# Row scores of two cross-attention layers in groups of four heads, on row tiles of the systolic array

## The chip, the cores and the metric

One NeuronCore of a Trainium2 chip runs the whole program. The metric is the time of one execution on the device in microseconds (us), the median over several runs. Engines are named as the profile names them: PE is the matrix engine (PEld its weight loads), ACT the scalar engine, DVE the vector engine, POOL the engine for general work, SP the engine that here issues every DMA.

## The reference, cut to what matters

A batch of 32 sequences of 112 tokens and 256 channels goes through two cross-attention layers against a context of 375 rows. Each layer has 16 heads; the head size is 16 in layer 0 and 64 in layer 1.

```python
# layer 0 (weights made ternary by bit_quant; layer norm)   # layer 1 (RMS norm, no scale on the scores)
q = layer_norm(x) @ bit_quant(Wq).T + bq                      # q = rms_norm(x) @ wq
k = context @ bit_quant(Wk).T + bk                            # k = context @ wk
v = context @ bit_quant(Wv).T + bv                            # v = context @ wv
scores = einsum('bqhd,bkhd->bhqk', q, k) * SCALE
out = einsum('bhqk,bkhd->bqhd', softmax(scores), v)
x = x + out @ bit_quant(Wo).T + bo                            # x = x + out @ wo
```

The softmax subtracts a number near the row's maximum from each score before the exponential. Any number near it does, as it cancels in the quotient; only overflow is to be avoided. So the maximum may come from less exact scores than those that are exponentiated.

## The kernel before

**Numbers.** A float32 operand is split into a float16 high part and a float16 remainder ("hi" and "lo"), and a product is made of two or three float16 matmuls. ACT reads a projection out of the accumulator memory (PSUM), DVE or ACT makes the hi part, POOL the lo part.

**Stages.** The loop runs over the 32 batches, and one turn of it (`body`, one function on each engine) works on three at once: the attention of layer 1 of batch b = n - 1, the attention of layer 0 and the projections of layer 1 of batch n, and the projections of layer 0 of batch m = n + 1. The order of every engine's instructions is written out by hand, and engines meet only at semaphores. The transpose of line 503, once a batch, starts at 45.9 us for the first and at 1549.8 us for the last of 32 batches, so a turn takes 48.5 us on average.

**Row scores.** Each batch, layer and head has one matmul of 375 columns whose only use is the row's maximum: `row_scores` (L482 to L491). Layer 0 takes 96 rows (three products of hi and lo parts, from `q0` and `K0`), layer 1 all 128 rows (`qA` and `KA`). They go by turns to the two banks of `mps`; DVE's `row_max` (L1029 to L1032) reduces each to a column of `mx`, and head h waits until the maximum of head h - 2 is taken. PE puts one or two of these matmuls between other tiles, the first 12 heads of layer 1 in one turn (`EARLY`), the last four at the start of the next.

**From maxima to scores.** PE turns `mx` over (`transpose_max0`, L498, into `sps`; `transpose_max1`, L493, into a bank of `proj`), ACT copies it to `mT`, SP's `rows0` or `rows1` puts it by DMA into one more row of `q0` or `qB`, and so the matmuls of `scores` (L505) subtract it. `scores` writes the two banks of `sps` by turns, ACT's `exp` (L833) empties them into six `prob` tiles, and `weigh` (L524) multiplies these with the values on column tiles of the array: 32 columns in layer 0 (L537), 64 in layer 1 (L544). In a turn these are `s0(0..11)` with `w0(0)`, `w0(4)`, `w0(8)`, then `s1(0..11)` with `w1(..)`; `scores(0, 0)` and `scores(0, 1)` of the next batch stand at the end of the turn.

**Projections.** The other tiles (K0, V0, K1, V1, q0, q1, xT, oT, O0, O1, mT1) go through the two banks of `proj` by turns. Which tile has which bank follows from `BODY_TURNS` (L54) by `turn` (L67): a tile waits until the tile two places before it in that list has been read out. A tile of K1 is read out by ACT in three pieces (`key_tile`, L769), O1 by DVE (`second_residual`, L1108).

**The queue of SP.** In a turn SP issues: `rows1`, `load_x`, `gather_queries0` (6 DMAs, after `ql0_ready`, which POOL gives), `gather_keys0` (3 DMAs, after `k_lo[0]`, which POOL gives behind DVE's hi part), `load`, `double_queries1` (4), `rows0`, `copy_kb1` (2), `store`. PE waits for the gathered `q0` and `K0` ahead of the first row scores of layer 0 (L691).

```python
# L491, one head; L616 to L625: where the last four heads of layer 1 stand in PE's order
pe.matmul(mps[0:T, h % 2, 0:S], q, k, start=True, stop=True).then_inc(max_full[layer], 1)
...
rows1(range(EARLY, EARLY + 1), b)
s0(2)
rows1(range(EARLY + 1, EARLY + 2), b)
s0(3)
```

Of the kernel before, what the change touches and what calls it, by code (L numbers as in the profile page):

```python
# [42 lines left out]
P = 128  # L43
# [8 lines left out]
LAYER1 = ("V1.3", "mT1", "V1.4", "V1.5", "oT0", "oT1", "O1")  # L52
# [31 lines left out]
def build(nc, x, ctxT, WqT0, bq, WkT0, bk, WvT0, bv, WoT0, bo, ln_g, ln_b, wq1, wk1, wv1, wo1, norm_w, out):  # L84
# [14 lines left out]
    with ExitStack() as ctx:  # L99
# [38 lines left out]
        q0 = sb("q0", [P, 2, 8, T], F16)  # L138
        kh0 = sb("kh0", [P, KT, S], F16)
# [28 lines left out]
        rec0 = sb("rec0", [P, 2, 2 * T], F32)  # L168
        rcp0 = sb("rcp0", [P, 2, 2 * T], F32)
        on0 = sb("on0", [P, 4, T], F32)  # L170
# [33 lines left out]
        q0_in = sem("q0_in")  # L204
        x_in = [sem(f"x_in{i}") for i in range(2)]
# [50 lines left out]

        def heads1(g):

            return range(4 * g, 4 * g + 4)
# [3 lines left out]
        def _(sp):  # L263
# [89 lines left out]
            def body(b, n, m):  # L353
# [8 lines left out]
                if m is not None:  # L362
                    gather_queries0(m)
                    gather_keys0(m)
# [15 lines left out]
            sp.wait_ge(setup_fill, 1)  # L380
            gather_queries0(0)
# [12 lines left out]
        def _(pe):  # L394
# [87 lines left out]
            def row_scores(layer, h, b):  # L482

                if h >= 2:
                    pe.wait_ge(max_done[layer], b * H + h - 1)
                if layer == 1:
                    pe.wait_ge(k_lo[1], b * H + h + 1)
                    q, k = qA[:, h, :], KA[:, h, :]
                else:
                    q, k = q0[0:96, h % 2, h // 2, :], K0[0:96, h // 2, :]  # L490
                pe.matmul(mps[0:T, h % 2, 0:S], q, k, start=True, stop=True).then_inc(max_full[layer], 1)  # L491
# [6 lines left out]
            def transpose_max0(b):  # L498

                pe.wait_ge(max_done[0], b * H + H)  # L500
                if b >= 2:
                    pe.wait_ge(exp_done[1], b * 12 - 12)
                pe.transpose(sps[0:H, 0, 0:T], mx[0][0:T, :], ident[0:T, 0:T]).then_inc(max0_turned, 1)
# [55 lines left out]
            def project_out(layer, b, early=(), of=None):  # L559
                bank, full = take(f"O{layer}", b)  # L560
                if layer == 0:
                    pe.wait_ge(ol0_ready, b * 2 + 2)
                    for n, (s, oo) in enumerate((s, oo) for s in range(4) for oo in (oh0, ol0)):
                        mm = pe.matmul(bank[0:T, 0:C], oo[:, s, :], wt0[:, 6 + s, :], start=n == 0, stop=n == 7)
                else:
                    for k in range(8):
                        if k in (3, 6):
                            rows1(early[2 * (k // 6):2 * (k // 6) + 2], of)
                        if k in (0, 4):
                            pe.wait_ge(ol1_ready, b * 2 + k // 4 + 1)  # L570
                        w = slice(C * k, C * k + C)
                        for n, (oo, ww) in enumerate(((oh1, wh1), (oh1, wl1), (ol1, wh1))):
                            mm = pe.matmul(bank[0:T, 0:C], oo[:, k, :], ww[:, 3, w],  # L573
                                           start=k == 0 and n == 0, stop=k == 7 and n == 2)
                mm.then_inc(full, 1)

            def rows1(heads, b):
                if b is not None:
                    for h in heads:
                        row_scores(1, h, b)  # L580

            def rows0(heads, m):
                if m is not None:
                    for h in heads:
                        row_scores(0, h, m)

            def body(b, n, m, parity):
# [6 lines left out]
                def s1(u):  # L594
                    if b is not None:
                        if u == 0:
                            pe.wait_ge(mrow_in[1], b * 32 + 32)
                            pe.wait_ge(qB1_ready, b * 4 + 4)
                            pe.wait_ge(kb1_in, b * 32 + 32)
# [67 lines left out]
                if n is not None:  # L667
                    project_out(0, n)
                s1(9)
                w1(4)  # L670
# [10 lines left out]
                if n is not None:  # L681
                    transpose_x(1, n)
# [681 lines left out]
```

## Time and profile before

| what | value |
|---|---|
| median of 3 runs | 1633.63 us (1632.91 to 1634.18) |
| the profiled execution's own time | 1632.77 us |
| its span, first to last instruction | 1630.7 us |
| granted TensorE clock, mean | 0.99 |
| busy: PE, PEld, DVE, ACT, POOL | 96%, 73%, 64%, 69%, 56% |

The profile is of one execution. A "busy" matmul includes the time in which the next one already runs, since matmuls are pipelined; how long PE is held by one is read from the distance between the starts of two neighbours in the timeline. A number in brackets behind a row is the idle time of the engine before it, with what ended it. The granted clock is at 0.8 and 0.6 in the first two of 40 slices of the span and at 0.9 or more from there on.

### The profile page before, as it was taken

Reading aid. Unit: us, or ns where it says so; the run is one execution under the profiler, and the core shown is the slowest. Engines: PE = TensorE matmul, PEld = TensorE weight load, DVE = VectorE, ACT = ScalarE, POOL = GpSimd, SP = SyncE. Lnnn points to the kernel's source line nnn. Section 1 sums busy time; section 2 is a strip of 40 time slices with the busy share of each in tenths; the row PEclk is TensorE's granted clock in tenths of the full one; section 3 lists DMA queues with packets and bytes.
Section 4 is the critical chain, followed back from the end, with each engine's and each line's share of the span. In section 5 each row is a group of like instructions: output and inputs, shape, how many; then the busy total and the mean of one; then the engine's idle time right before and its main releaser. Section 6 shows DMA issues by size and latency. Waiting matters only on the chain.

```text
span 1630.7 us, 50696 instructions
## 1 busy us (share of the span) xinstructions
PE 1564.1 (96%) x20674; PEld 1184.5 (73%) x20674; DVE 1048.5 (64%) x2621; ACT 1130.9 (69%) x2501; POOL 907.6 (56%) x1007
## 2 busy tenths in 40 slices
PE   2699999999999999999999999999999999999998
PEld 1377777777777777777777777777777777777776
DVE  4666666666666666666666666666666666666653
ACT  2477667777667777667777667777767777767764
POOL 6356565556565556565556565556565555565553
PEclk8699999999999999999999999999999999999999
DMA  4322332232332232332232332332332332332211
GB/s 123 83 51 51 64 57 50 54 59 47 64 58 49 54 63 43 63 63 45 55 65 43 61 63 44 59 62 42 61 63 44 62 58 47 57 63 49 49 24 37
DMA packets 153990, 91.68 MB, mean 56 GB/s; under 512 B 90417, under 2 KB 152993, under 8 KB 153761
## 3 DMA queue, kind: packets, MB, share of 16 engines
q1 hardware_dynamic: 153760, 88.46, 27.7%
q8 instruction: 165, 2.70, 0.7%
q14 instruction: 65, 0.52, 0.1%
HBM read 21.32 MB, written 3.67 MB: 15 GB/s over the span
## 4 chain that ended last, share of the span: by engine, by line
PE 76%; DMA 10%; SPq 3%; ACT 3%; DVE 3%; issue 3%; POOL 2%; POOLq 0%; ACTq 0%; DVEq 0%
PE proj L467 15%; PE proj L453 13%; PE mps L491 11%; DMA K<-kh 9%; PE proj L573 5%; PE proj L479 5%; PE ops L537 5%; PE ops L544 5%; PE sps L515 5%; PE sps L520 4%; PE sps L521 3%; SPq L307 2%; PE proj L418 2%; POOL kl L1229 2%; PE proj L410 1%
## 5 line engine op out<-in xcount | busy, mean ns | idle before, releaser
L1229 POOL TENSOR_TENSOR KA<-k,KA 64x375 f16<-64x375 f32 x512 | 459.8, 898 | 338.1 <-ACT k L781 310.5
L1032 DVE TENSOR_REDUCE mx<-mps 112x1 f32<-112x375 f32 x1024 | 516.1, 543 | 202.6 <-PE mps L491 202.3
L838 ACT ACTIVATE prob<-sps 128x448 f32<-128x448 f32 (+1 forms) x768 | 400.0, 541 | 137.9 <-PE sps L515 83.4
L780 ACT ACTIVATE KA<-proj 64x375 f16<-64x375 f32 x512 | 244.1, 477 | 88.7 <-PE proj L453 85.7
L544 PE MATMUL ops<-V,prob 128*64 128x65 f32 (+3 forms) x6144 | 199.8, 222 | 0.0
L520 PE MATMUL sps<-qA,KA 128*128 128x112 f16 (+1 forms) x1536 | 197.8, 216 | 1.3 <-ACT prob L838 0.7
L521 PE MATMUL sps<-qB,KB 128*128 128x112 f16 (+1 forms) x1536 | 196.1, 215 | 0.0
L544 PEld LDWEIGHTS ops<-V,prob 128*64 128x64 f32 (+3 forms) x6144 | 186.5, 130 | 9.4
L520 PEld LDWEIGHTS sps<-qA,KA 128*128 128x128 f16 (+1 forms) x1536 | 159.8, 110 | 25.2 <-ACT prob L838 7.2
L521 PEld LDWEIGHTS sps<-qB,KB 128*128 128x128 f16 (+1 forms) x1536 | 159.8, 110 | 10.0
L453 PE MATMUL proj<-ctxh,wh 128*128 128x375 f16 x512 | 166.5, 325 | 0.3 <-ACT k L781 0.3
L453 PE MATMUL proj<-ctxl,wh 128*128 128x375 f16 x512 | 165.7, 324 | 0.0
L453 PE MATMUL proj<-ctxh,wl 128*128 128x375 f16 x512 | 165.6, 323 | 0.0
L1229 POOL TENSOR_TENSOR xTl<-xT,xTh 128x224 f16<-128x224 f32 x64 | 39.3, 614 | 216.5 <-DVE xTh L1013 216.4
L491 PE MATMUL mps<-K,q 96*112 96x375 f16 x512 | 130.6, 336 | 22.6 <-DMA K<-kh 20.4
L794 ACT ACTIVATE V<-proj 128x512 f32<-128x512 f32 (+1 forms) x192 | 114.6, 597 | 51.9 <-PE proj L467 45.5
L467 PE MATMUL proj<-wh,ctxh 128*128 128x512 f16 (+1 forms) x384 | 145.8, 380 | 0.6 <-ACT k L781 0.6
L467 PE MATMUL proj<-wl,ctxh 128*128 128x512 f16 (+1 forms) x384 | 145.4, 379 | 0.0
L467 PE MATMUL proj<-wh,ctxl 128*128 128x512 f16 (+1 forms) x384 | 145.4, 379 | 0.0
L1229 POOL TENSOR_TENSOR qB<-q,qh 64x448 f16<-64x448 f32 x128 | 132.1, 1032 | 10.0
L491 PE MATMUL mps<-KA,qA 128*112 128x375 f16 x512 | 135.9, 325 | 1.1 <-DVE mx L1032 0.7
L515 PE MATMUL sps<-q,K 128*128 128x224 f16 (+1 forms) x768 | 133.2, 264 | 2.9 <-DMA q<-mT 2.1
(119 smaller groups left out, 3182.7 us busy)
## 6 DMA issues: line engine op xcount, KB each, us to landing
KB<-KA SPq DMA_DIRECT2D x64, 375.0 KB, 5.5
qA<-qh SPq DMA_DIRECT2D x128, 112.0 KB, 2.5
ctx<-in_ctxT SPq DMA_DIRECT2D x32, 375.0 KB, 5.4
K<-kh SPq DMA_DIRECT2D x64, 187.5 KB, 4.6
K<-kl SPq DMA_DIRECT2D x32, 187.5 KB, 4.5
x<-in_x SPq DMA_DIRECT2D x32, 112.0 KB, 2.1
q<-qh SPq DMA_DIRECT2D x128, 28.0 KB, 1.9
out<-xout SPq DMA_DIRECT2D x32, 112.0 KB, 3.1
```

The source lines that it names most:

```text
L453: mm = pe.matmul(proj[:, i, 0:S], w, c, start=k == 0 and n == 0, stop=k == KT - 1 and n == 2)
L467: mm = pe.matmul(proj[0:rows, i, :], c, w, start=k == 0 and n == 0, stop=k == KT - 1 and n == 2)
L491: pe.matmul(mps[0:T, h % 2, 0:S], q, k, start=True, stop=True).then_inc(max_full[layer], 1)
L515: mm = pe.matmul(sps[0:rows, u % 2, 2 * T * i:2 * T * i + 2 * T], K0[:, 2 * g + i, at:at + rows], q0[:, :, 2 * g + i, :], start=True, stop ...
L520: pe.matmul(o, KA[:, h, at:at + rows], qA[:, h, :], start=True, stop=False)
L521: mm = pe.matmul(o, KB[:, h, at:at + rows], qB[:, h, :], start=False, stop=True)
L544: mm = pe.matmul(ops[t:t + n, g % 2, (D1 + 1) * i:(D1 + 1) * (i + 1)], p[:, T * i + t:T * i + t + n], V1[0:rows, c, h, :], start=c == 0 an ...
L780: nc.scalar.activation(KA[r, 2 * t + half, :], bank[r, 0:S], ACT.Copy)
L794: nc.scalar.activation(V1[0:rows, u // 2, at:at + 8, 0:D1], bank[0:rows, :].rearrange("p (h d) -> p h d", d=D1), ACT.Copy).then_inc(free, 1)
L838: nc.scalar.activation(prob[0:rows, u % NPROB, :], sps[0:rows, u % 2, 0:G], ACT.Exp, scale=SCALE1 if layer else SCALE0).then_inc(exp_done[ ...
L1032: nc.vector.tensor_reduce(mx[layer][0:T, at:at + 1], mps[0:T, h % 2, 0:S], AX.X, ALU.max).then_inc(max_done[layer], 1)
L1229: nc.gpsimd.tensor_tensor(out, a, hi, ALU.subtract).then_inc(done, 1)
```

## The change

Layer 0's row scores now take the hi parts alone, packed so that 32 rows of the array hold two heads; a zero in the other head's 16 rows of the moving side's partner (`QR`, filled with zeros once by POOL) picks one of them. Four heads on the four row tiles form a group, written to four banks (both of `mps` and both of `sps`). Layer 1's row scores also take the hi parts alone, 64 rows each, two row tiles, again in groups of four (the last four heads in two groups of two). DVE reduces four at a time, and the next group waits for all maxima of the group before. Since `sps` is used, `transpose_max0` now writes to a bank of `ops`, and `scores(0, 0)` waits for the twelfth maximum of layer 1.

SP gets 12 more DMAs a turn (`gather_rows0`: 8 for `QR` after `qh0_ready`, 4 for `KR` after `k0_hi`), ahead of `gather_queries0` and `gather_keys0`. PE's wait for `q0` and `K0` moves to `scores(0, 0)`, its wait for `qA` to `s1(0)`. `project_out` is split, O1 into halves with a group of row scores between them. Several tiles change places, on PE, ACT and DVE alike: V0.0 goes ahead of `w1(4)`, V1.2 ahead of `scores(0, 0)`, `transpose_max1` behind V1.4, transposed x of layer 0 one score tile later, and DVE's statistics of x behind all four late maxima.

```diff
-    ["V1.3", "mT1", "V1.4", "xT0", "V1.5"]
-    + ["q0", "K1.0", "K0.0", "K0.1", "O0", "K1.1", "oT0", "xT1", "V0.0"]
-    + ["V0.1", "K1.2", "q1.0", "V0.2", "oT1", "q1.1", "K1.3", "V1.0", "K1.4", "K1.5", "V1.1", "K1.6",
-       "K1.7", "O1", "V1.2"]
+    ["V1.3", "V1.4", "mT1", "xT0", "V1.5"]
+    + ["q0", "K1.0", "K0.0", "K0.1", "O0", "V0.0", "K1.1", "oT0", "xT1"]
+    + ["V0.1", "K1.2", "q1.0", "V0.2", "oT1", "q1.1", "K1.3", "V1.0", "K1.4", "V1.1", "K1.5", "O1", "K1.6", "K1.7", "V1.2"]
...
+            def gather_rows0(n):
+                sp.wait_ge(qh0_ready, n + 1)
+                for q in range(4):
+                    for head in range(2):
+                        at = 32 * q + 16 * head
+                        sp.dma_start(QR[at:at + 16, head, :, :], qh0[64 * head + q:64 * head + 64:4, :, :]
+                                     ).then_inc(qr_in, 16)
+                sp.wait_ge(k0_hi, n * 2 + 2)
+                for q in range(4):
+                    sp.dma_start(KR[32 * q:32 * q + 32, :, :], kh0[q:P:4, :, :]).then_inc(kr_in, 16)
...
+            def rows0(i, b):
+                if b is not None:
+                    t, head = divmod(i, 2)
+                    if i == 0:
+                        pe.wait_ge(qr_in, b * 128 + 128)
+                        pe.wait_ge(kr_in, b * 64 + 64)
+                    else:
+                        pe.wait_ge(max_done[0], b * H + 4 * i)
+                    for q in range(4):
+                        r = slice(32 * q, 32 * q + 32)
+                        pe.matmul(row_bank(q), QR[r, head, t, :], KR[r, t, :], start=True, stop=True,
+                                  tile_position=(32 * q, 0)).then_inc(max_full[0], 1)
+            def rows1(heads, b):
+                last = heads[-1]
+                pe.wait_ge(qh1_ready, b * 2 + 1 + heads[0] // 8)
+                taken(pe, f"K1.{last // 2}", b)
+                if heads[0] > 0:
+                    pe.wait_ge(max_done[1], b * H + heads[0])
+                for h in heads:
+                    r = slice(64 * (h % 2), 64 * (h % 2) + 64)
+                    pe.matmul(row_bank(h % 4 if h < EARLY else h % 2), qh1[r, h // 8, h % 8 // 2, :], KA[r, h, :],
+                              start=True, stop=True, tile_position=(64 * (h % 2), 0)).then_inc(max_full[1], 1)
...
-                rows1(range(EARLY, EARLY + 1), b)
+                late_rows1(EARLY, b)
+                v1(3, 0)
                 s0(2)
-                rows1(range(EARLY + 1, EARLY + 2), b)
+                late_rows1(EARLY + 2, b)
                 s0(3)
-                v1(3, 0)
+                v1(3, 1)
                 s0(4)
-                rows1(range(EARLY + 2, EARLY + 3), b)
-                v1(3, 1)
+                v1(4, 0)
                 s0(5)
-                rows1(range(EARLY + 3, H), b)
                 w0(0)
                 s0(6)
+                v1(4, 1)
                 if b is not None:
                     transpose_max1(b)
-                v1(4, 0)
                 s0(7)
-                v1(4, 1)
                 s0(8)
+                w0(4)
+                s0(9)
                 if m is not None:
                     transpose_x(0, m)
-                s0(9)
-                w0(4)
                 s0(10)
...
-                maxima(1, range(EARLY, 14), b)
+                maxima(1, range(EARLY, H), b)
                 if m is not None:
                     statistics(0, m, 1 - parity)
-                maxima(1, range(14, H), b)
```

PE's order in the second half of a turn is then (before, one or two row scores stood behind nearly every tile):

```python
transpose_x(1, n); value_tile0(1); rows0(0, m); key_tile1(2); queries1(0, n); rows0(1, m)
value_tile0(2); transpose_out(1, b); queries1(1, n); rows0(2, m); key_tile1(3); value_tile1(0)
rows0(3, m); key_tile1(4); value_tile1(1); transpose_max0(m); rows1(range(0, 4), n)
key_tile1(5); project_out1(0, b); rows1(range(4, 8), n); project_out1(1, b); key_tile1(6)
rows1(range(8, EARLY), n); key_tile1(7); value_tile1(2); scores(0, 0, m); scores(0, 1, m)
```

## Rows read from the trace of the kernel before

**Rows 1.** The page: busy time and share of each engine; the last chain by engine.

```profile
PE 1564.1 (96%) x20674; PEld 1184.5 (73%) x20674; DVE 1048.5 (64%) x2621; ACT 1130.9 (69%) x2501; POOL 907.6 (56%) x1007
...
PE 76%; DMA 10%; SPq 3%; ACT 3%; DVE 3%; issue 3%; POOL 2%; POOLq 0%; ACTq 0%; DVEq 0%
```

**Rows 2.** Timeline of PE around layer 0's first row scores: start, us, engine, line, count.

```profile
806.19 0.27 PE L418 MATMUL proj<-wt,ctxl 128*128 128x256 f16 x1
806.89 0.50 PE L491 MATMUL mps<-K,q 96*112 96x375 f16 x2 [0.43 <-DMA K<-kh]
...
854.34 0.41 PE L426 MATMUL proj<-ident,xn 112*128 112x112 f32 x2
854.59 0.28 PE L418 MATMUL proj<-wt,ctxh 128*128 128x256 f16 x1
...
855.33 0.50 PE L491 MATMUL mps<-K,q 96*112 96x375 f16 x2
855.67 0.28 PE L418 MATMUL proj<-wt,ctxh 128*128 128x256 f16 x1
...
856.11 0.32 PE L453 MATMUL proj<-ctxh,wh 128*128 128x375 f16 x1
...
857.06 0.48 PE L491 MATMUL mps<-K,q 96*112 96x375 f16 x2
...
858.57 0.48 PE L491 MATMUL mps<-K,q 96*112 96x375 f16 x2
```

**Rows 3.** Waits of the whole run: us in total, times, longest us.

```profile
PE mps L491 <- DMA K<-kh: 20.4, 26, 7.1
```

**Rows 4.** Timeline of PE: into and out of tiles of 32 columns.

```profile
830.97 0.32 PE L491 MATMUL mps<-KA,qA 128*112 128x375 f16 x1
831.22 0.98 PE L537 MATMUL ops<-prob,V 128*32 128x112 f32 x32
832.14 0.36 PE L515 MATMUL sps<-q,K 128*128 128x224 f16 x2
```

**Rows 5.** Timeline of PE, 831.22 to 831.26 alone: the first four on column tiles.

```profile
831.22 0.30 PE L537 MATMUL ops<-prob,V 128*32 128x112 f32 x4
```

**Rows 6.** Timeline of PE: four untiled float32 matmuls of 112 columns.

```profile
803.13 0.55 PE L556 MATMUL proj<-ident,on 112*128 112x112 f32 x4
```

**Rows 7.** Lines of the whole run: weight loads of 112 and of 16 columns.

```profile
L491 PEld LDWEIGHTS mps<-KA,qA 128*112 128x112 f16 x512 | 64.3, 129 | 28.7 <-DVE mx L1032 7.9 <-DMA qA<-qh 1.0
...
L503 PEld LDWEIGHTS sps<-ident,mx 112*16 112x16 f32 x32 | 2.9, 90 | 4.7 <-DVE mx L1032 1.0
```

**Rows 8.** Timeline of SP's issues in one turn.

```profile
843.01 3.02 SPq L315 DMA_DIRECT2D q<-qh  x4
846.08 1.23 SPq L315 DMA_DIRECT2D q<-ql  x2
848.87 0.57 SPq L307 DMA_DIRECT2D K<-kh  x1
```

**Rows 9.** DMA issues: count, KB each, median us from issue to landing.

```profile
K<-kh SPq DMA_DIRECT2D x64, 187.5 KB, 4.6
...
x<-in_x SPq DMA_DIRECT2D x32, 112.0 KB, 2.1
```

**Rows 10.** Timeline of DVE ahead of the row scores of layer 0.

```profile
853.98 0.83 DVE L1062 CAST oh<-o 128x448 f16<-128x448 f32 x1 [2.57 <-ACT o L843]
...
856.01 0.99 DVE L1032 TENSOR_REDUCE mx<-mps 112x1 f32<-112x375 f32 x2
```

**Rows 11.** Timeline of ACT: a K1 tile read out, then layer 0's exponentials.

```profile
821.61 0.97 ACT L780 ACTIVATE KA<-proj 64x375 f16<-64x375 f32 x2 [0.65 <-PE proj L453]
822.59 0.49 ACT L781 ACTIVATE k<-proj 128x375 f32<-128x375 f32 x1
...
826.82 0.98 ACT L838 ACTIVATE prob<-sps 128x448 f32<-128x448 f32 x2 [2.40 <-PE sps L515]
...
832.64 0.25 ACT L800 ACTIVATE mT<-proj 16x112 f16<-16x112 f32 x1 [0.27 <-PE proj L496]
...
834.13 0.60 ACT L794 ACTIVATE V<-proj 119x512 f32<-119x512 f32 x1
```

More of the change, by code:

```diff
@@ L380, in _ @@
             sp.wait_ge(setup_fill, 1)
+            gather_rows0(0)
             gather_queries0(0)
@@ L557, in transpose_out @@
                 mm.then_inc(full, 1)
[L559 to L574, printed above, removed]
-                mm.then_inc(full, 1)
@@ L577, in rows1, with project_out0 @@
-            def rows1(heads, b):
-                if b is not None:
[L579 to L585, printed above, removed]
+            def project_out0(b):
+                bank, full = take("O0", b)
+                pe.wait_ge(ol0_ready, b * 2 + 2)
+                for n, (s, oo) in enumerate((s, oo) for s in range(4) for oo in (oh0, ol0)):
+                    mm = pe.matmul(bank[0:T, 0:C], oo[:, s, :], wt0[:, 6 + s, :], start=n == 0, stop=n == 7)
+                mm.then_inc(full, 1)
@@ new lines, in project_out1 @@
+            def project_out1(half, b):
+                i, before = turn("O1", b, LAST)
+                if half == 0:
+                    pe.wait_ge(proj_read[i], before)
+                pe.wait_ge(ol1_ready, b * 2 + half + 1)
+                for k in range(4 * half, 4 * half + 4):
+                    w = slice(C * k, C * k + C)
+                    for n, (oo, ww) in enumerate(((oh1, wh1), (oh1, wl1), (ol1, wh1))):
+                        mm = pe.matmul(proj[0:T, i, 0:C], oo[:, k, :], ww[:, 3, w],
+                                       start=k == 0 and n == 0, stop=k == 7 and n == 2)
+                if half == 1:
+                    mm.then_inc(proj_full[i], 1)
@@ L587, in body, with late_rows1 @@
+            def late_rows1(first, b):
+                if b is not None:
+                    rows1(range(first, first + 2), b)
             def body(b, n, m, parity):
@@ L667, in body @@
                 if n is not None:
-                    project_out(0, n)
+                    project_out0(n)
                 s1(9)
+                if m is not None:
+                    value_tile0(0, m, 1 - parity)
                 w1(4)
@@ L703, in body @@
                     queries1(1, n)
-                    rows0(range(6, 8), m)
+                    rows0(2, m)
                     key_tile1(3, n, parity)
-                    rows0(range(8, 10), m)
                     if b is None:
@@ L709, in body @@
                     value_tile1(0, n, parity)
[L710 removed]
+                    rows0(3, m)
                     key_tile1(4, n, parity)
[L712 to L714 removed]
                     value_tile1(1, n, parity)
@@ L745, in _ @@
                 value_tile0(c, 0, 0)
+            for i in range(4):
+                rows0(i, 0)
+            transpose_max0(0)
             pe.wait_ge(q0_in, 96)
             pe.wait_ge(k0_in, 48)
-            rows0(range(H), 0)
-            transpose_max0(0)
             pe.wait_ge(mrow_in[0], 16)
@@ L900, in body @@
                         rsqrt(1, n)
+                    if m is not None and u == 9:
+                        values0(0, m)
                     if b is None and u in (2, 5):
@@ L924, in body @@
                     values1(0, n)
-                    for j in range(4, 6):
-                        key_tile(1, j, 1.0, 0.0, n)
+                    key_tile(1, 4, 1.0, 0.0, n)
                     values1(1, n)
@@ L929, in body @@
                         row_max0(m)
-                    for j in range(6, 8):
+                    for j in range(5, 8):
                         key_tile(1, j, 1.0, 0.0, n)
+                    values1(2, n)
                     if m is not None:
@@ L1173, in body @@
                     x_hi(1, n)
-                maxima(0, range(2), m)
+                maxima(0, range(4), m)
                 if n is None:
@@ L1178, in body @@
                 else:
-                    maxima(0, range(2, 6), m)
+                    maxima(0, range(4, 8), m)
                     queries1_hi(0, n)
```

107 lines of the change are left out of this document (50 added, 57 removed).

## The prediction

> **What bounds the kernel now.** I read the page first: PE is busy 96% of the span, and 76% of the chain that ended last lies on it, 10% on DMA [rows 1]. Then I looked in PE's timeline for gaps between neighbours, since a busy share counts overlapping matmuls twice. There is hardly one: a matmul of 375 columns is followed .16 us later by the next (.33 or .34 per pair of row scores, .95 for the six of a K1 tile) [rows 2]. So PE's stream of starts is the time, and what shortens it pays in full as long as no wait opens. The one regular gap is ahead of the first row scores of layer 0, where PE waits for the gather of `K0`: the neighbours 806.19 and 806.89 are .70 apart, where a V0 matmul holds PE for .11, hence .59; in the next turn .30, as the four V0 matmuls from 854.59 on take .44 like those from 855.67 on, and 855.33 follows [rows 2]. Over the run this wait shows 20.4 us, 7.1 of them at the start [rows 3]; the other 13.3 over 31 turns are .43, and as the row counts from the modelled end of a matmul, some .1 more is lost: I take .50 us a turn.
>
> **Row scores of layer 0.** Removed: 16 matmuls, 8 pairs of .33 [rows 2], 2.61 us a turn. Added: four groups. No row shows row tiles, but column tiles stand in this trace. Four float32 matmuls of 112 columns, untiled, take .55, less the last one's .26 of latency .10 apart [rows 6]; on column tiles four start within .04 [rows 5], and 32 of them take .92 from first start to the next line, that is eight rounds of about .10 and a rest [rows 4]. So four tiles really run at once. Changing to tiles and back costs: the matmul at 830.97 would let the next start at 831.13, which starts at 831.22, so .09 in; .92 less eight rounds of .10 leaves .10 to .12 out [rows 4]. I assume the same for row tiles: .09 in, .02 for four starts, .16 for 375 columns, .10 out, .37 a group. Four groups are 1.47, a saving of 1.14. The bounds: if the four do not overlap, .09 + .64 + .10 = .83 a group, a loss of .18 each; if changing mode cost nothing, .18 and a saving of 1.9 a turn.
>
> The Trainium skill ("TensorE: Matmul & The Clock Gate", "Measured speedup vs the span model") gives 3.07 times for four row tiles of 32 rows and 512 columns, not 4; no row here shows row tiles. By it a group's columns hold PE for .64 / 3.07 = .21 instead of .18, an estimate, and the whole comes out about 4 us later. The same page ("The cost: per-tile semaphore tail") charges some 26 ns for each matmul that counts up a semaphore; all four do here, so a group's maxima would begin up to .08 later, which counts at the two places below where PE waits for them: another 5 us. I leave both out of the sum.
>
> **Row scores of layer 1.** Twelve heads, 12 x .163 = 1.96 [rows 2], become three groups of four on two row tiles: .09 + .01 + two rounds of .16 + .10 = .52 each, 1.55, a saving of .41. The last four (.65) become two groups of two at .09 + .01 + .16 + .10 = .36: a loss of .06. Same bounds as above: .83 and .51 without overlap.
>
> **The gather.** PE now waits for `KR` and `QR`. SP's issues take .6 to .76 each [rows 8]; I take .7. Eight for `QR` can start at `qh0_ready`, which is POOL's `ql` (about .6) and a little more ahead of 843.01, so at 842.3, and end at 847.9. The four for `KR` follow; DVE's `kh0` is done by then, as POOL's `kl`, which comes after it, is done at 848.87 [rows 8]. They end at 850.7, and with 48 KB each they land within the 2.1 of a 112 KB load (against 4.6 for `K0`) [rows 9]: 852.8, over 2 us before PE comes (855.03). The .50 goes. Behind these twelve stand `gather_queries0`, `gather_keys0` and the next context: 8.4 us later. `K0` then lands near 862; its reader `scores(0, 0)` is at the turn's end, ten us on. Should SP's issues cost twice that, the cover of 2 us is gone and the old wait is back.
>
> Sum so far: 1.14 + .41 - .06 + .50 = 1.99 us a turn.
>
> **What is late next.** I follow the new order on PE, DVE and ACT.
> *rows0(1)* waits for all four maxima of the group before. DVE reaches the first maxima 1.67 after xT1 (854.34 to 856.01), held by ACT's copy of oT0 and by `normalise1` [rows 2, 10]; nothing in the change makes that sooner. Two maxima take .99 [rows 10], four 2.0: done at 3.67. PE has xT1 .25 (854.34 to 854.59), V0.1 .44, the group .37, K1.2 .95 and q1.0 1.18 (857.06 + .33 to 858.57) [rows 2], 3.19, and .09 in: it waits .40. The groups after it have 2.2 to 2.7 us of other tiles each, DVE's four maxima and its casts fit, and I cost them at nothing; that cover is thin, a tenth or two.
> *V1.2* has K1.6's bank. ACT's three pieces take .97 + .49 = 1.46 [rows 11] and begin .2 after K1.6; PE has a group and K1.7, .52 + .95: it waits .18.
> *The second late group* waits for the two maxima of the first: .36 + .99 and a little, 1.41 after its start; PE has .27 of its own, half of V1.3 (.65, three matmuls of 512 columns, an estimate from .16 per 375) and s0(2) (.19, two of 224 columns by the same measure), and .09: it waits .22. Behind it DVE's statistics come later, and ACT's `rsqrt`, which stands before exp(4), with them.
> *mT1* moves behind V1.4. ACT then has V1.4 (.60) and mT (.25) [rows 11] between exp(6) and exp(7), while PE has only s0(7), s0(8) and then `w0(4)`, which needs exp(7); exp(0, 10), behind the transposed x, is needed by `s1(0)`. An exponential takes .44 in a pair [rows 11]. I get waits of .1 at s0(8), .1 in `w0(4)` and .1 at `s1(0)`: .30. The row of maxima reaches `qB` .1 or .2 before `s1(0)`; it was 1.3 us further off.
> Together 1.10. They can be nothing, if PE's drains for the change of mode fall into them and DVE comes sooner; or about double, as each moves what follows.
>
> **The sum.** 1.99 - 1.10 = .89 a turn, 31 turns, 27.6 us. At the start PE waits 7.1 for `K0` [rows 3]; `KR` comes about 1 us sooner (three more issues, but no wait for POOL's `ql`, and a DMA shorter by 2.5). The profiled execution took 1632.8 (1630.7 of span and 2.1 around it); 1632.8 - 28.6 = 1604. The median of the runs is .9 above it: I say 1605. With half or one and a half of the waits, 1588 to 1622.
>
> **Rivals.**
> *The row tiles do not overlap* (slower). Place: the starts within a group, d apart. I took .007 (.02 for three). Each further .01 costs .01 x (4 groups x 3 + 5 groups x 1) = .17 a turn, so from d = .06 the kernel is slower. At d = .16, one after the other, the groups cost 4 x .46 + 3 x .31 + 2 x .15 = 3.07 more, and PE, later, waits .6 less: .89 - 2.47 = -1.58 a turn, 1632.8 + 49 - 1 = 1681. Against it: rows 4 to 6, for columns; for it: no row of row tiles.
> *Weight loads one after the other.* A load of 112 columns is recorded at 129 ns, one of 16 at 90 [rows 7], .04 for 96 columns, .047 for 112. If each tile waits for its own load, d = .04 (taken down from .047): .89 - .56 = .33, 1622. For it: the loads of a group can't hide behind a matmul that must drain first. Against: on column tiles the four start within .04 altogether [rows 5].
> *The waits are double*, 2.2: PE is then bound by ACT between exp(6) and `s1(0)`, by DVE after xT1: 1.99 - 2.2 = -.2, 1638.
> *No new wait opens*: 1.99 x 31 + 1, 1570. For it: DVE and ACT are busy 64% and 69% [rows 1]; against: the waits are local, and each comes out of a row.
>
> **Chances.** The forecast .52, double waits .12, loads one after the other .14, no wait .12, no overlap .10. The range 1575 to 1650 leaves out the last and half of the one before it. Within .2% of the old time, 3.3 us, is about what a measurement can't tell from no change: .06. Faster: nearly all of the first, third and fourth, .72. Slower: no overlap, most of double waits, a little of the rest, .22.
>
> **What would show it.** Right: in a group of layer 0 four starts within .05, the next tile about .28 after the first; no wait for a DMA ahead of `rows0(0)`; PE waiting for DVE ahead of `rows0(1)` (.4) and the second late group (.2); ACT's releases ahead of `w0(4)` and `s1(0)`. A turn of 47.6 instead of 48.5. Wrong: four starts .16 apart (the first rival) or .04 (the second); `QR` or `KR` landing after PE has come; waits ahead of every group, which would make DVE the bound of that stretch; or a turn under 47.

## The result

| | before | after |
|---|---|---|
| median of 4 runs each, us | 1633.28 (1632.91 to 1634.18) | 1620.78 (1619.04 to 1622.46) |
| ratio, with its 95% interval | | .9923 (.9905 to .9940) |
| profiled execution, its span, us | 1632.77, 1630.7 | 1622.46, 1620.7 |
| a steady turn, mean of 27, us | 48.70 | 48.37 |

The kernel is .8% faster, by 12.5 us in the medians; 28.6 had been forecast. A turn is measured here from one transpose of layer 0's maxima on PE to the next, over the middle of the run (48.5 in the prediction was an average with its ends). A turn lost .33 us, not .89.

The page of after, first its head, then the last chain by engine, against [rows 1]:

```profile
span 1620.7 us, 50827 instructions
PE 1535.3 (95%) x20674; PEld 1097.1 (68%) x20674; DVE 1042.0 (64%) x2621; ACT 1114.7 (69%) x2501; POOL 897.4 (55%) x1008
...
PE 80%; DVE 8%; ACT 6%; issue 2%; POOL 2%; DMA 1%; SPq 1%; POOLq 0%; ACTq 0%; DVEq 0%
```

DMA's share of the chain falls from 10% to 1%: the wait for the gather is gone. But DVE and ACT rise from 3% each to 8% and 6%: what PE no longer owes to DMA it owes to them now. PE's records shrink by 29 us while the span shrinks by 10, so the stream has gained gaps.

Waits of after (us in total, times, longest us); the wait of [rows 3] has become the third row:

```profile
ACT small L842 <- DVE small L1019: 68.9, 63, 3.1
...
PEld proj L501 <- POOL xTl L1259: 26.9, 32, 4.4
...
PE mps L515 <- DMA KR<-kh: 5.6, 1, 5.6
...
PE sps L559 <- DMA qB<-mT: 3.9, 6, 1.3
```

`KR` is waited for once, at the start. The other three rows come back below: the `rsqrt` of layer norm behind DVE's statistics (68.9 us; 56.2 before), q1 behind POOL, s1(0) behind the row of maxima. SP's queue in one turn, as in [rows 8], shows why:

```profile
739.97 5.87 SPq L317 DMA_DIRECT2D QR<-qh  x8
745.88 2.50 SPq L321 DMA_DIRECT2D KR<-kh  x4
748.43 3.08 SPq L335 DMA_DIRECT2D q<-qh  x4
```

Twelve issues take 8.4 us, as forecast. The last `KR` is issued at 748.4 and lands some 2.0 later (the median of that DMA), at 750.4; PE comes at 753.27. The cover is 2.9 us.

PE's timeline of after around the first two groups of layer 0, the place of [rows 2]:

```profile
753.06 0.27 PE L440 MATMUL proj<-wt,ctxl 128*128 128x256 f16 x1
753.27 0.36 PE L515 MATMUL mps<-KR,QR 32*112 32x375 f16 x2
753.27 0.37 PE L515 MATMUL sps<-KR,QR 32*112 32x375 f16 x2
753.59 0.33 PE L475 MATMUL proj<-ctxh,wh 128*128 128x375 f16 x1
...
754.40 0.32 PE L475 MATMUL proj<-ctxh,wl 128*128 128x375 f16 x1
755.04 0.22 PE L501 MATMUL proj<-xTh,wh 128*128 128x112 f16 x1 [0.32 <-POOL xTl L1259]
...
756.18 0.21 PE L501 MATMUL proj<-xTh,wl 128*128 128x112 f16 x1
756.32 0.36 PE L515 MATMUL mps<-KR,QR 32*112 32x375 f16 x2
756.33 0.37 PE L515 MATMUL sps<-KR,QR 32*112 32x375 f16 x2
756.62 0.32 PE L440 MATMUL proj<-wt,ctxh 128*119 128x256 f16 x1
```

Four matmuls start within .01 and the next tile .30 to .33 after the first (four groups, means of 27 turns): the row tiles overlap. PE does wait in this stretch, but not ahead of `rows0(1)`: it waits ahead of q1.0, where 755.04 follows 754.40, of which the K1 matmul holds .16. So .48 is lost there. Group two follows q1.0 without a wait (756.32 is .14 behind 756.18: .05 for the matmul, .09 to change mode).

**Where the turn's .33 comes from**, by distances between PE's starts, means of 27 turns, in us (the forecast's terms in the last column; the "late groups" are the two groups of two heads of layer 1):

| term | measured | forecast |
|---|---|---|
| row scores of layer 0, 2.72 to 1.63 | +1.09 | +1.14 |
| row scores of layer 1, 2.69 to 2.44 | +.25 | +.35 |
| wait for the gather | +.54 | +.50 |
| wait for layer 1's x (q1.0; forecast at rows0(1)) | -.48 | -.40 |
| second late group | -.31 | -.22 |
| V1.2's bank | -.20 | -.18 |
| s0(8) .15, w0(4) .10, s1(0) .21 | -.46 | -.30 |
| q1.1, stalls among K1 and V0 tiles | -.10 | 0 |
| sum | +.33 | +.89 |

Thirty intervals between the 31 later transposes and the first make 9.9; the first transpose comes 1.3 sooner (44.61, was 45.91), the first interval is .7 shorter in place of .3, and the end after the last transpose is 1.9 longer. Of that .97 is K1.5, which now stands behind the transpose, and 1.1 is s1(0) in the last turn, which waits 1.46 where it waited .40; smaller waits there take .2 off. The sum is the span's 10.0.

### The profile page after: what moved, and what is told of

It is laid out like the page before. It is cut to its first block, busy times and chain, and to the rows that moved or that the text cites. A ratio compares the mean times of both kernels' runs of the same rounds, so it can differ in the third digit from the quotient of the medians.

```text
span 1620.7 us, 50827 instructions
## 1 busy us (share of the span) xinstructions
PE 1535.3 (95%) x20674; PEld 1097.1 (68%) x20674; DVE 1042.0 (64%) x2621; ACT 1114.7 (69%) x2501; POOL 897.4 (55%) x1008
## 3 DMA queue, kind: packets, MB, share of 16 engines
q8 instruction: 164, 2.69, 0.7%
## 4 chain that ended last, share of the span: by engine, by line
PE 80%; DVE 8%; ACT 6%; issue 2%; POOL 2%; DMA 1%; SPq 1%; POOLq 0%; ACTq 0%; DVEq 0%
PE proj L475 14%; PE proj L489 13%; PE ops L583 8%; PE sps L559 6%; PE proj L501 5%; PE proj L614 5%; PE ops L576 5%; PE sps L560 5%; PE sps L554 5%; PE mps L527 3%; DVE mx L1065 3%; PE proj L432 2%; ACT KA L810 2%; PE proj L440 2%; PE mps L515 2%
## 5 line engine op out<-in xcount | busy, mean ns | idle before, releaser
L1259 POOL TENSOR_TENSOR KA<-k,KA 64x375 f16<-64x375 f32 x512 | 449.7, 878 | 399.4 <-ACT k L811 374.3
L1065 DVE TENSOR_REDUCE mx<-mps 112x1 f32<-112x375 f32 x576 | 288.6, 543 | 200.1 <-PE mps L527 144.0
L1065 DVE TENSOR_REDUCE mx<-sps 112x1 f32<-112x375 f32 x448 | 222.1, 537 | 0.0
L1259 POOL TENSOR_TENSOR ol<-o,oh 128x224 f16<-128x224 f32 (+1 forms) x128 | 105.4, 823 | 67.6 <-DVE oh L1094 53.2
L811 ACT ACTIVATE k<-proj 128x375 f32<-128x375 f32 x256 | 123.7, 483 | 3.0
```

Of the source, the lines that this page charges most:

```text
L811: nc.scalar.activation(slot, bank[:, 0:S], ACT.Identity, scale=scale, bias=bias).then_inc(free, 1)
L1065: nc.vector.tensor_reduce(mx[layer][0:T, at:at + 1], bank, AX.X, ALU.max).then_inc(max_done[layer], 1)
L1259: nc.gpsimd.tensor_tensor(out, a, hi, ALU.subtract).then_inc(done, 1)
```

## The experiments

"Before" ran beside each, with medians of 1632.0 to 1632.7 us, and each ratio is against it.

**Layer 1's x before the fourth normalisation.** DVE's order ahead of the first group:

```diff
                     normalise1(2, b)
-                    normalise1(3, b)
...
                 if n is not None:
                     x_hi(1, n)
                 maxima(0, range(4), m)
+                if b is not None:
+                    normalise1(3, b)
```

> Changed against the kernel after: DVE makes the hi part of layer 1's transposed x before normalise1(3), which moves behind the first four maxima of layer 0. In the trace of the kernel after, PE waits .48 us a turn ahead of q1.0 for POOL's lo part of that x, and not ahead of rows0(1), where the prediction had put .40. Theory A (each wait stands by itself): the .48 goes and little opens behind it, since the maxima begin sooner too: 31 x .4 to .48 = 12 to 15 us less, about 1607. Rival B (the waits hand on to each other, DVE after xT1 being the bound): PE then waits .3 to .4 ahead of rows0(1), 0 to 3 us less, 1618 to 1621.

Measured: 1610.59 us, ratio .9867 (.9853 to .9882), 10 us under after. The chain in after, on DVE and then on POOL, and the same stretch of PE in the experiment:

```profile
753.62 0.42 DVE L1086 TENSOR_TENSOR on<-ops,rcp 112x256 f32<-112x256 f32 x1
753.96 0.27 DVE L1042 CAST xTh<-xT 128x224 f16<-128x224 f32 x1
754.14 0.99 DVE L1065 TENSOR_REDUCE mx<-mps 112x1 f32<-112x375 f32 x2
755.06 0.99 DVE L1065 TENSOR_REDUCE mx<-sps 112x1 f32<-112x375 f32 x2
```

```profile
754.37 0.61 POOL L1259 TENSOR_TENSOR xTl<-xT,xTh 128x224 f16<-128x224 f32 x1 [0.72 <-DVE xTh L1042]
```

```profile
747.97 0.32 PE L475 MATMUL proj<-ctxh,wl 128*128 128x375 f16 x1
748.22 0.22 PE L501 MATMUL proj<-xTh,wh 128*128 128x112 f16 x1
```

Normalisation ends at 754.04, then the cast, then POOL's lo part until 754.98, and q1.0 at 755.04 needs it. With the cast first, PE goes from K1's last matmul to q1.0 in .25 instead of .64. The wait of .48 falls to .09, and only .04 takes its place (V0.2 starts .34 behind the second group instead of .30): the fourth maximum's end, which the forecast had charged to `rows0(1)`, holds nobody (in after it is done at 756.05, PE comes at 756.32). The turn is 48.01, .36 shorter. So the wait stood nearly by itself, though 10 us is under the 12 to 15 expected.

**The late groups further apart.** PE's order:

```diff
                 late_rows1(EARLY, b)
                 v1(3, 0)
                 s0(2)
+                v1(3, 1)
                 late_rows1(EARLY + 2, b)
                 s0(3)
-                v1(3, 1)
-                s0(4)
                 v1(4, 0)
+                s0(4)
                 s0(5)
```

> Changed against the kernel after: on PE the second half of V1.3 goes between the two late groups of layer 1's row scores (late 12, V1.3a, s0(2), V1.3b, late 14, s0(3), V1.4a, s0(4), s0(5)). PE waits .31 us a turn ahead of the second late group for DVE's maxima of the first. Theory A (separate waits): 31 x .3 = 9 us less, about 1611. Rival B (handed on): the late maxima, DVE's statistics and ACT's rsqrt behind them come as late as before or later, and PE waits as much more in w0(4) or at s1(0): 1618 to 1622.

Measured: 1632.76 us, ratio 1.0001 (.9991 to 1.0010), 12 us above after: the wrong direction. The .31 ahead of the second late group is gone, but .56 appears ahead of s0(6) and .12 at other tiles of s0. ACT of the experiment, then its PE:

```profile
780.82 0.54 ACT L868 ACTIVATE prob<-sps 128x448 f32<-128x448 f32 x1 [0.70 <-PE sps L554]
782.29 0.20 ACT L842 ACTIVATE small<-small 112x1 f32<-112x1 f32 x1 [0.93 <-DVE small L1019]
...
782.64 0.53 ACT L868 ACTIVATE prob<-sps 128x448 f32<-128x448 f32 x1
```

```profile
781.74 0.98 PE L576 MATMUL ops<-prob,V 128*32 128x112 f32 x32
783.22 0.37 PE L554 MATMUL sps<-q,K 128*128 128x224 f16 x2 [0.49 <-ACT prob L868]
```

Between exp(3) at 780.82 and exp(4) at 782.64 ACT stands .93 for DVE's statistics of x (`small`): the `rsqrt` of L842 is written ahead of exp(4), and the statistics stand behind the late maxima, which now come later. s0(6) needs the bank that exp(4) empties. The cheaper order on PE met a queue on ACT.

**mT1 ahead of the second half of V1.4**, on PE and ACT:

```diff
-                v1(4, 1)
                 if b is not None:
                     transpose_max1(b)
+                v1(4, 1)
...
-                        values1(4, b)
                         row_max1(b)
+                        values1(4, b)
```

> Changed against the kernel after: transpose_max1 goes ahead of the second half of V1.4, and ACT copies the maxima before it reads V1.4 out. PE waits .21 us a turn more than before at s1(0), .10 inside w0(4), .15 among s0(7) to s0(11). Theory A (the row of maxima reaches qB too late for s1(0)): it comes .85 us sooner, the wait at s1(0) goes, 31 x .2 = 6 us less, 1614. Rival B (ACT's exponentials hold s1(0), as it waits for exp(0, 10)): no change, 1619 to 1622.

Measured: 1624.89 us, ratio .9954 (.9940 to .9969), 4 us above after. s1(0)'s wait fell from .21 to .12 and the .15 of s0(8) went, but mT1 itself waits .18 and `w0(4)` .13 more. The wait was shifted, not removed; the turn is 48.44.

**Weight loads of 128 columns in the groups.** The stationary slices of `QR` and `qh1` are 128 columns wide (the last 16 belong to the next heads or are padding) and the output takes the whole bank; the first 112 rows are used as before. So the second group of layer 1 has to wait for both halves of `qh1`, which costs it nothing here.

```diff
-                        pe.matmul(row_bank(q), QR[r, head, t, :], KR[r, t, :], ...
+                        pe.matmul(whole_bank(q), QR[r, head, T * t:T * t + P], KR[r, t, :], ...
...
-                    pe.matmul(row_bank(...), qh1[r, h // 8, h % 8 // 2, :], KA[r, h, :],
+                    pe.matmul(whole_bank(...), qh1[r, T * (h // 2):T * (h // 2) + P], KA[r, h, :],
```

> Changed against the kernel after: the stationary side of every row score is 128 columns wide instead of 112 (16 columns of the neighbour or of zeros, whose 16 rows of output nobody reads). The groups came out .04 to .06 us longer than predicted: in layer 0 the next tile starts .31 after the last of four, in layer 1 the second pair starts .20 after the first. Theory A (the first weight load after a change of mode can't hide, and 112 columns load slowly: 129 ns recorded against 98 for 128 columns): the load gets some .03 shorter, 9 rounds a turn, 31 x .27 = 8 us less, 1612, and .31 and .20 become about .28 and .17. Rival B (tiles at once stream slower, or PSUM takes them slower): the same distances, 1619 to 1622.

Measured: 1618.20 us, ratio .9907 (.9890 to .9923), 2.6 under after, where 8 had been expected. The groups of instructions by line, of after and of the experiment (busy, mean ns; then idle before and its releasers):

```profile
L527 PE MATMUL mps<-KA,qh 64*112 64x375 f16 x320 | 58.8, 361 | 9.5 <-DVE mx L1065 9.5
...
L515 PEld LDWEIGHTS mps<-KR,QR 32*112 32x112 f16 x256 | 16.2, 123 | 38.2 <-DVE mx L1065 20.3 <-issue 12.5
```

```profile
L533 PE MATMUL mps<-KA,qh 64*128 64x375 f16 x320 | 53.5, 329 | 9.5 <-DVE mx L1071 9.5
...
L521 PEld LDWEIGHTS mps<-KR,QR 32*128 32x128 f16 x256 | 12.1, 91 | 38.2 <-DVE mx L1071 20.3 <-issue 12.5
```

And a group of its timeline, to be set against the second group of after (756.32 to 756.62):

```profile
753.68 0.33 PE L521 MATMUL mps<-KR,QR 32*128 32x375 f16 x2
753.68 0.33 PE L521 MATMUL sps<-KR,QR 32*128 32x375 f16 x2
753.95 0.32 PE L446 MATMUL proj<-wt,ctxh 128*119 128x256 f16 x1
```

More columns load faster: 91 ns for 128, 123 for 112. From the first start of the second group to the next tile it takes .268 instead of .302 (means), and a late pair's time falls from .300 to .267; the second pair of a group of layer 1 starts .17 behind the first instead of .20. So the forecast's group was short by a load that nothing hides: in after the four loads of that group start at 756.32, with their own matmuls, while those of a second round start at 764.60, beside the matmuls of the first (764.56) and .16 ahead of theirs. It is one such load for each group: the second round of layer 1 is no shorter with 128 columns (.253 to the next tile in both runs). The first and the fourth group of layer 0 gain nothing, as K1.2 and K1.4 behind them wait for ACT to read out xT1 and K1.3 (done at 750.87 and 759.34 in the experiment; the tiles start at 750.93 and 759.40). The other groups gave .24 a turn, of which .06 came back as waits, half of it at V1.2's bank; the turn is 48.20.

The Trainium skill ("TensorE: Matmul & The Clock Gate", "Weight-path perf modes — Fast Weight Load (FWL) and DoubleRow") says that the fast load is on where the weights number 128 and are not float32; the 91 and 123 ns of these rows agree, on row tiles too.

**DVE's statistics back between the two pairs of late maxima.**

```diff
-                maxima(1, range(EARLY, H), b)
+                maxima(1, range(EARLY, EARLY + 2), b)
                 if m is not None:
                     dve.wait_ge(x_in[m % 2], m // 2 * 16 + 16)
                     statistics(0, m, 1 - parity)
+                maxima(1, range(EARLY + 2, H), b)
+                if m is not None:
                     normalise_x(0, m, 1 - parity)
```

> Changed against the kernel after: one edit of the change undone, DVE's statistics of x go back between the second and the third of the four late maxima. In the trace of the kernel after, ACT stands idle from the end of exp(0, 3) at 776.46 to rsqrt at 777.36, since rsqrt, ahead of exp(0, 4), waits for these statistics, which now lie behind all four late maxima. Theory C (that wait holds the exponentials up to s1(0)): rsqrt comes .8 us sooner, the waits at s0(8), in w0(4) and at s1(0), together .4 to .5 us a turn, go or halve: 6 to 14 us less, 1607 to 1615. Rival D (those waits come from the order of V1.4, mT1 and the transposed x on PE and ACT): 1618 to 1622.

Measured: 1621.44 us, ratio .9932 (.9918 to .9947): no change against after. ACT of the experiment, and of after:

```profile
775.56 0.54 ACT L868 ACTIVATE prob<-sps 128x448 f32<-128x448 f32 x1 [0.35 <-PE sps L554]
776.00 0.19 ACT L842 ACTIVATE small<-small 112x1 f32<-112x1 f32 x1
...
779.10 0.60 ACT L824 ACTIVATE V<-proj 119x512 f32<-119x512 f32 x1
779.59 0.24 ACT L830 ACTIVATE mT<-proj 16x112 f16<-16x112 f32 x1
779.73 0.94 ACT L868 ACTIVATE prob<-sps 128x448 f32<-128x448 f32 x2
```

```profile
775.91 0.54 ACT L868 ACTIVATE prob<-sps 128x448 f32<-128x448 f32 x1 [0.36 <-PE sps L554]
777.36 0.20 ACT L842 ACTIVATE small<-small 112x1 f32<-112x1 f32 x1 [0.91 <-DVE small L1019]
...
779.45 0.62 ACT L824 ACTIVATE V<-proj 119x512 f32<-119x512 f32 x1
779.94 0.24 ACT L830 ACTIVATE mT<-proj 16x112 f16<-16x112 f32 x1
780.08 0.94 ACT L868 ACTIVATE prob<-sps 128x448 f32<-128x448 f32 x2
```

The `rsqrt` now follows exp(3) at once: ACT's .91 of idle is gone, and the time does not move. exp(7), the first of the last row's pair, still stands behind the copies of V1.4 and mT, so `w0(4)` ends no sooner: its wait grows from .10 to .25, by the .15 that s0(8) no longer waits.

**Statistics between, and the late groups apart**: the edits of the second and the fifth experiment together.

> Changed against the kernel after: f1_stats_between and e2_late_apart together. The late groups set apart took the .31 wait away and opened .56 ahead of s0(6) and .12 more at s0(7) and s0(8), 12 us slower. Theory C (what opened is ACT's rsqrt, waiting for statistics behind the later maxima): with the statistics ahead of them both gains come, .31 for the wait and .3 for what f1 gives, 15 to 20 us less than the kernel after, 1601 to 1606. Rival D: the second late group itself comes too late for what follows, and it stays above 1620.

Measured: 1612.80 us, ratio .9878 (.9863 to .9893): 8 under after, 20 under the late groups alone. So the wait that the second experiment opened was the `rsqrt`: the .56 ahead of s0(6) is gone. The gain is half of the 15 to 20 expected, as `w0(4)` still waits .25; the turn is 48.05.

**ACT's order alone:** the row of maxima is copied right behind exp(6), V1.4 one exponential later.

```diff
                     if u == 6 and b is not None:
-                        values1(4, b)
                         row_max1(b)
+                    if u == 7 and b is not None:
+                        values1(4, b)
```

> Changed against the kernel after: on ACT alone, the copy of layer 1's maxima goes ahead of V1.4's read-out, and that read-out behind exp(0, 7). Theory D (the waits inside w0(4) and among s0 come from ACT doing V1.4 and the maxima ahead of exp(0, 7), the one at s1(0) from the row of maxima coming late): exp(0, 7) comes .4 sooner, the DMAs .5 sooner; .3 us a turn, 9 us less, about 1611. Rival (V1.4's bank is then missed by the transposed x, or exp(0, 10) holds s1(0)): 1618 to 1623.

Measured: 1617.17 us, ratio .9909 (.9895 to .9924), 3.6 under after, where 9 had been expected. `w0(4)`'s .10 is gone; .15 at s0(8) and .16 at s1(0) stay. With the fifth experiment this points to two causes that stand side by side: the statistics hold exp(4) to exp(6), the copies hold exp(7), and taking away one leaves the other. No run has these two edits alone; the last of all has them with three more.

**No overlap in layer 0.** All four heads of a group take rows 0 to 31, so they go one after the other on one tile (and the maxima are those of other heads):

```diff
-                        pe.matmul(row_bank(q), QR[r, head, t, :], KR[r, t, :], start=True, stop=True,
-                                  tile_position=(32 * q, 0)).then_inc(max_full[0], 1)
+                        pe.matmul(row_bank(q), QR[0:32, head, t, :], KR[0:32, t, :], start=True, stop=True,
+                                  tile_position=(0, 0)).then_inc(max_full[0], 1)
```

> Changed against the kernel after: the four matmuls of each group of layer 0 all use the first row tile, so that they must run one after the other; the mode changes, banks, waits and DMAs stay. (All four take the first quarter of the heads, so the maxima subtracted are those of other heads.) By the forecast's first rival this is the price of no overlap: 3 x .157 = .46 more in each of four groups, 1.85 a turn, of which the .48 wait ahead of q1.0 hides one group's share: 1.4 x 31 = 43 us more, about 1664. Rival: the groups' tail or DVE's maxima set the pace, so that overlap is worth little: below 1640.

Measured: 1666.64 us, ratio 1.0213 (1.0197 to 1.0228), 46 above after. PE's timeline, one group and the tile behind it:

```profile
778.08 0.52 PE L515 MATMUL mps<-KR,QR 32*112 32x375 f16 x2
778.44 0.48 PE L515 MATMUL sps<-KR,QR 32*112 32x375 f16 x2
778.85 0.32 PE L440 MATMUL proj<-wt,ctxh 128*119 128x256 f16 x1
```

From first start to the next tile it is .77 where after has .30: the overlap of layer 0 alone is worth more than the whole gain. The wait at q1.0 falls from .48 to .04, since the group before it takes the time; that is the one place in layer 0 where a shorter group gave back what it won.

**No overlap in layer 1**, by the same means: rows 0 to 63 for every head.

```diff
-                    r = slice(64 * (h % 2), 64 * (h % 2) + 64)
-                    pe.matmul(..., qh1[r, h // 8, h % 8 // 2, :], KA[r, h, :],
-                              start=True, stop=True, tile_position=(64 * (h % 2), 0))
+                    r = slice(0, 64)
+                    pe.matmul(..., qh1[r, h // 8, h % 8 // 2, :], KA[r, h - h % 2, :],
+                              start=True, stop=True, tile_position=(0, 0))
```

> Changed against the kernel after: the row scores of layer 1 all use the first row tile (odd heads take the keys of the even head below them), so that pairs no longer run at once. If overlap pays as in the trace: .31 more in each of three groups of four, .16 in each of two late groups, of which the wait ahead of the second late group hides .16: 1.1 x 31 = 33 us more, about 1654. Rival: the layer's waits hide more of it: below 1640.

Measured: 1648.25 us, ratio 1.0099 (1.0084 to 1.0114), 27.5 above after, where 33 had been expected. The expectation had counted that PE, later, waits less for the second late group (.34 in place of .49 from the last matmul of s0(2), the change of mode included); it had not counted V1.2's bank, whose wait falls from .20 to .01.

**Three and more edits together.** The statistics between, x first and 128 columns:

> Changed against the kernel after: f1_stats_between, e1_x_early and e4_cols128 together. If the waits are separate, the gains add: 10 and 3 us measured, and what f1 gives (6 to 14): 1594 to 1602. If they hand on to each other, the sum comes out at less than two thirds of that: above 1604.

Measured: 1604.67 us, ratio .9829 (.9814 to .9844), 16 under after. That misses the range of separate waits, which counted 6 to 14 for the statistics; but the three alone gave 12 (10.2, 2.6 and -.7), so none of their gain was lost together. With the late groups apart as well:

> Changed against the kernel after: f3_stats_x_cols with the late groups set apart as well. By theory C .31 a turn more than f3, 9 us, 1585 to 1593; by rival D slower than f3 by 5 us or more.

Measured: 1596.18 us, ratio .9776 (.9760 to .9793); here the late groups' distance gives 8.5 us of the 9 expected, which cost 12 when it was tried alone. With ACT's order in addition:

> Changed against the kernel after: f4_all and h1_act_order together. By theory D .3 to .4 us a turn less than f4_all, which measured 1596: 1584 to 1588. By its rival 1595 to 1598.

Measured: 1588.63 us (1587.54 to 1589.51), ratio .9732 (.9715 to .9748), 2.7% under before and 32 under after; its turn is 47.31; 7.5 under the run before it, where 9 to 12 had been expected. This version beats both kernels. Its page, span and last chain:

```profile
span 1587.7 us, 50828 instructions
...
PE 89%; ACT 4%; issue 2%; DVE 2%; SPq 1%; DMA 1%; POOL 0%; POOLq 0%; DVEq 0%; ACTq 0%
```

and its PE around `w0(4)`:

```profile
763.36 0.55 PE L560 MATMUL sps<-q,K 128*128 128x224 f16 x4
763.84 0.98 PE L582 MATMUL ops<-prob,V 128*32 128x112 f32 x32
764.75 0.37 PE L560 MATMUL sps<-q,K 128*128 128x224 f16 x2
```

DVE's share of the chain is 2% (8% in after), POOL's 0% (2%). s0(7), s0(8) and `w0(4)` follow one another without a gap: four starts of .10 and .09 to change mode lie between 763.36 and 763.84. Of the 51 us between after and the rival "no new wait" (1570) this makes up 32, 2.6 of them by shorter loads that the rival did not have; what is left of the waits is V1.2's bank, .24 a turn, q1.1 and the two tiles ahead of it, .30 (of which .25 stood there before), q1.0, .10, s1(0), .08, and V0.2, .07. ACT's order, without which s0(10) does not wait behind the transposed x, opened .13 there.

ACT's order gave 7.5 us here and 3.6 alone. The four parts alone (x first 10.2, 128 columns 2.6, statistics with the late groups 8.0, ACT's order 3.6) make 24.4; together they give 32.2, as one cause of two that stand side by side shows only when the other is gone.

## Why the prediction was wrong

It had the direction, the overlap and most places of the new waits, but less than half of the gain came: in its terms .89 a turn were forecast and .33 measured. The steps that failed are the waits, 1.55 a turn where 1.10 were summed, above all the one at `rows0(1)`, which opened ahead of q1.0 instead, through POOL, and the length of a group, in which the first weight load was taken to be hidden. Point by point:

*The overlap.* Right. Column tiles in [rows 4] and [rows 5] stood for row tiles rightly: starts 3 to 4 ns apart, .093 to change mode in, .092 out (.251 from the last start of a group to the next tile, less the .159 between neighbours, in the two runs on one tile). The two experiments without overlap price it at 46 and 27.5 us, so the rival of 1681 was the right one to fear.

*A group's length.* Step "I assume the same for row tiles ... .16 for 375 columns": the columns with the load ahead of them hold PE for .20 (.292 from the fourth start of the second group to the next tile, less .092 out). The run with one tile in layer 0 shows the same: its first matmul holds PE for .203, the second and third for .159. As four starts took .01 and not .02, that group took .395, forecast .37; the first and fourth, with the K1 tiles that wait behind them, .415 and .424. A pair took .39 and not .36, a group of layer 1 .55 and not .52. In all the groups cost 4.07 a turn instead of 3.74. The row scores still gave 1.34 of the forecast 1.49, and that was luck: the removed ones had held PE for 5.41 and not 5.22, as two waits of .10 for ACT to read out a K1 tile went with them, ahead of V1.1 and O1 (the last pair of layer 0 and the third of layer 1 take .42 to the next tile in before, other pairs .32 to .34).

The experiment with 128 columns shows most of the term: .034 a group, by which the load of 112 columns is longer and which nothing hides. The rival of loads one after the other had the right kind of cost in the wrong number: not one for each tile (the starts are 3 ns apart), but one for each group. Its time, 1622 with .33 a turn, is what was measured, but only by coincidence: it had the forecast's waits and starts .04 apart.

The Trainium skill's factor of 3.07 ("TensorE: Matmul & The Clock Gate", "Measured speedup vs the span model") had made a group's columns .21, an estimate; the trace agrees, with .302 less .092 = .210 in the second group. With loads of 128 columns it is .268 less .092 = .176, below the estimate and the sum's .18.

*The gather.* Right: twelve issues in 8.4 us, a cover of 2.9 (forecast over 2), the .50 gained (.54).

*The wait at rows0(1).* This step failed by place and price. The order on DVE was read rightly (normalisation holds the cast), but PE was led past q1.0 to the maxima: the step costed q1.0 at its own 1.18 and did not ask who makes its operand. q1.0 needs POOL's lo part of x, one engine further from the same late cast: .48, and having waited there PE finds the maxima done. The sum had .40 at the wrong place, so that the number came near is luck; [rows 10] leaves out, between its two lines, the cast that POOL's subtraction waits for:

```profile
855.82 0.27 DVE L1013 CAST xTh<-xT 128x224 f16<-128x224 f32 x1
```

*V1.2 and the second late group.* Right in place; .20 and .31 against .18 and .22. The late group's extra is the change of mode: the second maximum ends 1.40 behind the first start (773.66 to 775.06 in after), as forecast (1.41), but PE starts the second group .15 after that (775.21), where the step had let the .09 run during the wait.

A group's maxima begin .40 behind its first start, where those of a single matmul of before began .36 behind it (764.56 to 764.96 in after, 824.15 to 824.51 in before). That is the weight load again: with 128 columns it is .37 (753.68 to 754.04 in that run), with as many matmuls that count up a semaphore. So of the .08 that the prediction drew, as an estimate, from the Trainium skill's charge of some 26 ns for each matmul that counts up a semaphore ("TensorE: Matmul & The Clock Gate", "The cost: per-tile semaphore tail"), no more than .01 is seen at DVE's first reduction, which needs the first count alone.

*s0(8), w0(4), s1(0).* Underrated, .30 against .46. The step named ACT's copies; it mentioned the statistics without a price. They are the second of two causes, as three runs show: ACT's order alone, the statistics alone, and both together with three other edits. s1(0)'s share is .12 in most turns and 1.2 and 1.3 in two of 27, when the row of maxima lands late; what makes that DMA late then was not found. A part of the same rise, .10 a turn at q1.1 and among K1 and V0 tiles, had no term in the sum.

*The arithmetic.* New waits 1.55 instead of 1.10 and savings 1.88 instead of 1.99: .56 a turn, of which .45 is waits and .11 the row scores less the gather's extra. Over 31 turns 17 us; the measured end lies 16 above the forecast. "The waits are double" was 2.2; they are 1.4 times.

## What to carry to other kernels

A matmul group that gets shorter is paid only as far as what feeds the next tile comes sooner: for every tile behind it, name who makes each operand, through all engines, lo parts included, not only the tile whose wait was in mind. A wait can have two causes side by side; a run that removes one and changes nothing does not clear it, and the pair has to be tried together (here 0 and 3.6 us alone; 7.5 for the second behind the first and three other edits). After a change of the array's mode the first weight load had nothing to hide behind here, so try the 128 columns that load faster, even where 112 are used (.034 a group, where the next tile waits for nothing else; 2.6 us of the whole run).

## What the runs showed of the hardware that was not expected

- A weight load of 128 float16 columns is shorter than one of 112: 91 to 92 ns against 123, on row tiles of 32 and of 64 rows. Where nothing hides it, the difference shows in the stream, .034 a group.
- Changing into row tiles costs PE .093 us and out of them .092, about what column tiles take [rows 4]; four starts on row tiles lie 3 to 4 ns apart.
- On two row tiles the second pair of a group starts .20 behind the first, with 128-column loads .17, against .16 for one untiled matmul of 375 columns [rows 2]; from the second pair on it is .16 again (.253 to the next tile, less .092 out).
